# Second feed-forward of a macaron block on 8 cores: where norm and routing of its second chunk stand on VectorE, and how its last product is stored

## What was changed

Four things change, all in the second feed-forward.

1. Small steps (norm and routing of chunk 1) are taken only behind the low half of an expert, 6 at a time, and no longer between the high half and the low half. The norm still starts at expert 2 of chunk 0 but finishes at expert 4 instead of 3. Routing starts at expert 0 of chunk 1 instead of expert 7 of chunk 0, and finishes at expert 2 instead of 1.
2. The transposes, input product and gate product of chunk 1 come at experts 5, 6, 7 instead of 4, 5, 6, with what ScalarE and VectorE do for them.
3. As routing weights are there later, experts 0 and 1 of chunk 1 are both added at expert 2, and the routing rows go to TensorE at expert 3.
4. The last `down` of all writes its two tiles to two banks, finishes tile 0 first, and each tile is added and stored by itself.

```diff
-        ROUTE_AT = {(1, 0): 6, (1, 1): 1, (2, 0): 1, (2, 1): 2}
-        INPUT_BANKS = {..., (2, 1): (4, 7, 6)}
+        ROUTE_AT = {(1, 0): 6, (1, 1): 1, (2, 0): 1, (2, 1): 3}
+        INPUT_BANKS = {..., (2, 1): (5, 7, 6)}
+        INPUT_AT = {1: 4, 2: 5}
...
             def down(c, e):
+                last_of_all = (n, c, e) == (2, 1, EXPERTS - 1)
+                if last_of_all:
+                    wait_bank(pe, 7)
...
+                    by_tile = last_of_all and last == HT
+                    for ht, t in [(ht, t) for t in ts for ht in hts] if by_tile else [(ht, t) for ht in hts for t in ts]:
+                        b = 7 if last_of_all and t else 4 + s
...
+                        if by_tile and (t, ht) == (0, HT - 1):
+                            ins.then_inc(s_first_tile, 1)
...
-                    if c == 0 and 4 <= e <= 6:
-                        (pe_ffn_transposes, pe_ffn_hidden, pe_ffn_gate)[e - 4](pe, n, 1)
+                    if c == 0 and 0 <= e - INPUT_AT[n] <= 2:
+                        (pe_ffn_transposes, pe_ffn_hidden, pe_ffn_gate)[e - INPUT_AT[n]](pe, n, 1)
...
-                    if (n, c, e) in ((1, 0, 7), (2, 0, 6)):
+                    if (n, c, e) in ((1, 0, 7), (2, 0, 7)):
                         act_ffn_hidden_hi(act, n, 1)
...
-                    if (n, c, e) == (2, 0, 4):
+                    if (n, c, e) == (2, 0, 5):
                         act_ffn_transposed(act, 2, 1)
-                    if (n, c, e) in ((1, 0, EXPERTS - 1), (2, 1, 0)):
+                    if (n, c, e) in ((1, 0, EXPERTS - 1), (2, 1, 1)):
                         act_route_exp(act, n, 1)
...
                         dve.tensor_copy(hi, units).then_inc(f["hi_dve"], 1)
-                        advance(between, n_between)
...
             def add(c, e):
-                dve.wait_ge(f["dn_full"], q + 1)
+                if last_of_all:
+                    dve.wait_ge(s_first_tile, 1)
+                else:
+                    dve.wait_ge(f["dn_full"], q + 1)
...
+                    if last_of_all and k == 0:
+                        ins.then_inc(s_first_added, 1)
+                        dve.wait_ge(f["dn_full"], q + 1)
...
-                    pace = 3 * n
+                    pace = 3
...
-                        if c == 0 and e in (2, 3):
-                            pace = 5
+                        pace = 6
                         if (c, e) == (0, 7):
+                            dve_ffn_hidden_lo(dve, 2, 1)
+                        if (c, e) == (1, 0):
                             dve_ffn_gate(dve, 2, 1)
                             small = route_weights(dve, 2, 1)
-                        if (c, e) in ((0, 7), (1, 0)):
-                            pace = 4
+                        if (c, e) == (1, 1):
+                            pace = STEPS_TO_EXP - 6
...
-                    if (n, c, e) in (..., (2, 0, 3), (2, 1, 1)):
+                    if (n, c, e) in (..., (2, 0, 4), (2, 1, 2)):
                         finish(small)
-                    if (n, c, e) == (2, 0, 5):
+                    if (n, c, e) == (2, 0, 6):
                         dve_ffn_hidden(dve, 2, 1)
-                    if (n, c, e) == (2, 0, 6):
-                        dve_ffn_hidden_lo(dve, n, 1)
...
                         if (n, c, e) == (2, 1, 1):
                             add(0, EXPERTS - 1)
-                        add(c, e - 1)
+                        elif (n, c, e) == (2, 1, 2):
+                            add(1, 0)
+                            add(1, 1)
+                        else:
+                            add(c, e - 1)
...
-            for c, (t0, tiles) in enumerate(CHUNKS[2]):
-                sp.wait_ge(F[2]["added"], EXPERTS * (c + 1))
-                sp.dma_start(out[t0:t0 + tiles]..., X[:, t0:t0 + tiles, :]).then_inc(s_out, 16)
+            sp.wait_ge(F[2]["added"], EXPERTS)
+            sp.dma_start(out[first[0]:first[0] + first[1]]..., X[:, first[0]:first[0] + first[1], :]).then_inc(s_out, 16)
+            sp.wait_ge(s_first_added, 1)
+            sp.dma_start(out[last[0]], X[:, last[0], :]).then_inc(s_out, 16)
+            sp.wait_ge(F[2]["added"], 2 * EXPERTS)
+            sp.dma_start(out[last[0] + 1], X[:, last[0] + 1, :]).then_inc(s_out, 16)
```

More of the change, by code:

```diff
@@ L190, in build @@
         s_out = sem("stored")
+        s_first_tile, s_first_added = sem("last_first_tile_full"), sem("last_first_tile_added")
         def ffn_semaphores(n):
@@ L352, in normed @@
             return sum(tiles for _, tiles in CHUNKS[n][:c + 1])
-        ROUTE_AT = {(1, 0): 6, (1, 1): 1, (2, 0): 1, (2, 1): 2}
-        INPUT_BANKS = {(1, 0): (6, 7, 6), (1, 1): (4, 5, 6), (2, 0): (7, 7, 7), (2, 1): (4, 7, 6)}
+        ROUTE_AT = {(1, 0): 6, (1, 1): 1, (2, 0): 1, (2, 1): 3}
+        INPUT_BANKS = {(1, 0): (6, 7, 6), (1, 1): (4, 5, 6), (2, 0): (7, 7, 7), (2, 1): (5, 7, 6)}
+        INPUT_AT = {1: 4, 2: 5}
         PARTS = {1: ((0, 1, "act", "dve"), (1, 2, "act", "dve"), (2, 3, "act", "dve"), (3, 4, "act", "dve")),
@@ L452, in down @@
                     wait_part(pe, n, "lo", q, k)
[L453 to L461, removed]
+                    hts, ts = range(first, last), range(CHUNKS[n][c][1])
+                    by_tile = last_of_all and last == HT
+                    for ht, t in [(ht, t) for t in ts for ht in hts] if by_tile else [(ht, t) for ht in hts for t in ts]:
+                        b = 7 if last_of_all and t else 4 + s
+                        o, cols = bank[b][:, P * t:P * (t + 1)], slice(P * t, P * (t + 1))
+                        m_h, m_l = mid_hi[:, s, ht, cols], mid_lo[:, s, ht, cols]
+                        pe.matmul(o, m_h, w2_hi[:, e, ht, :], start=(ht == 0 and (t == 0 or last_of_all)), stop=False,
+                                  skip_group_check=True)
+                        pe.matmul(o, m_h, w2_lo[:, e, ht, :], start=False, stop=False, skip_group_check=True)
+                        ins = pe.matmul(o, m_l, w2_hi[:, e, ht, :], start=False, stop=(ht == HT - 1),
+                                        skip_group_check=True)
+                        if by_tile and (t, ht) == (0, HT - 1):
+                            ins.then_inc(s_first_tile, 1)
                 ins.then_inc(f["dn_full"], 1)
@@ L673, in add @@
                 for k in range(tiles):
-                    ins = dve.scalar_tensor_tensor(out=X[:, t0 + k, :], in0=bank[4 + e % 2][:, P * k:P * (k + 1)],
+                    b = 7 if last_of_all and k else 4 + e % 2
+                    ins = dve.scalar_tensor_tensor(out=X[:, t0 + k, :], in0=bank[b][:, P * k:P * (k + 1)],
                                                    scalar=route[:, t0 + k, e:e + 1], in1=X[:, t0 + k, :],
                                                    op0=ALU.mult, op1=ALU.add)
+                    if last_of_all and k == 0:
+                        ins.then_inc(s_first_added, 1)
+                        dve.wait_ge(f["dn_full"], q + 1)
                 ins.then_inc(f["added"], 1)
@@ L745, in ffn_dve @@
                         dve_fold_bias_lo(dve)
-                    if (n, c, e) in ((1, 0, 1), (1, 0, 3), (1, 1, 0), (1, 1, 2), (1, 1, 7), (2, 0, 3), (2, 1, 1)):
+                    if (n, c, e) in ((1, 0, 1), (1, 0, 3), (1, 1, 0), (1, 1, 2), (1, 1, 7), (2, 0, 4), (2, 1, 2)):
                         finish(small)
@@ L1419, in _ @@
             load_experts(3)
-            for c, (t0, tiles) in enumerate(CHUNKS[2]):
-                sp.wait_ge(F[2]["added"], EXPERTS * (c + 1))
-                sp.dma_start(out[t0:t0 + tiles].rearrange("t p d -> p t d"),
-                             X[:, t0:t0 + tiles, :]).then_inc(s_out, 16)
-            sp.wait_ge(s_out, 16 * len(CHUNKS[2]))
+            first, last = CHUNKS[2]
+            sp.wait_ge(F[2]["added"], EXPERTS)
+            sp.dma_start(out[first[0]:first[0] + first[1]].rearrange("t p d -> p t d"),
+                         X[:, first[0]:first[0] + first[1], :]).then_inc(s_out, 16)
+            sp.wait_ge(s_first_added, 1)
+            sp.dma_start(out[last[0]], X[:, last[0], :]).then_inc(s_out, 16)
+            sp.wait_ge(F[2]["added"], 2 * EXPERTS)
+            sp.dma_start(out[last[0] + 1], X[:, last[0] + 1, :]).then_inc(s_out, 16)
+            sp.wait_ge(s_out, 16 * 3)
         @block.gpsimd
```

## The program it belongs to

```python
x = x + 0.5 * ffn(layernorm(x))
x = x + attention(layernorm(x))
x = x + 0.5 * ffn(layernorm(x))          # the change acts here

def ffn(x):                               # D = 128, 8 experts, hidden 512, top 2
    t = x @ W_in + b_in
    probs = softmax(t @ W_gate + b_gate)
    topv, topi = top_k(probs, 2); topv = topv / sum(topv)
    route = zeros; route[token, topi] = topv
    mid = relu(einsum('nd,edh->neh', t, W1) + b1)      # all 8 experts are computed
    eout = einsum('neh,ehd->ned', mid, W2) + b2
    return einsum('ne,ned->nd', route, eout) @ W_out + b_out
```

## The kernel as it stood

| | kernel before |
|---|---|
| time, median of 3 | 297.33 us |
| the profiled execution's own time | 297.36 us |
| its span (slowest core, core 5) | 295.6 us |
| spans of the 8 cores | 288.0 to 295.6 us |
| busy: TensorE / VectorE / ScalarE / GpSimd | 255.0 / 229.4 / 193.4 / 102.7 us |
| VectorE's add of one tile of an expert (L674), mean of 96 | 342 ns |
| chain of waits, by engine | PE 48%, DVE 27%, ACT 8%, issue 6% |

### One profiled run, no edit

The page is one execution under the profiler, slowest core; times in us unless marked ns, Lnnn a source line. Parts: engine busy times, 40 slices in busy tenths (PEclk is TensorE's granted clock), DMA queues, the critical chain, the costliest instruction groups (busy, mean ns, idle before and its releaser), DMA issues.

```text
span 295.6 us, 7646 instructions; the slowest of 8 cores (288.0 to 295.6 us)
## 1 busy us (share of the span) xinstructions
PE 255.0 (86%) x2970; PEld 188.8 (64%) x2970; DVE 229.4 (78%) x672; ACT 193.4 (65%) x367; POOL 102.7 (35%) x113
## 2 busy tenths in 40 slices
PE   0599999999999999937899799799869998797993
PEld 0276877777767676514677566567647776675892
DVE  3436999988899999988777888988982078768673
ACT  2339999788998988527356354456526776386581
POOL 6332002000050063755999333334233034133341
PEclk9999999999999999968799999999968999999999
DMA  7992000000000000000000000000000000000000
GB/s 147 246 352 95 1 3 0 2 2 2 1 2 2 1 2 2 1 0 0 2 3 3 0 3 2 0 2 3 2 0 2 3 2 0 2 1 2 20 0 20
DMA packets 3219, 6.94 MB, mean 23 GB/s; under 512 B 240, under 2 KB 1904, under 8 KB 3184
## 3 DMA queue, kind: packets, MB, share of 16 engines
q1 hardware_dynamic: 3184, 6.45, 7.5%
HBM read 6.19 MB, written 0.26 MB: 22 GB/s over the span
## 4 chain that ended last, share of the span: by engine, by line
PE 48%; DVE 27%; ACT 8%; issue 6%; POOL 5%; DMA 4%; SPq 1%; ACTq 0%; DVEq 0%
PE PS L1200 5%; ACT shared L561 4%; PE PS L457 4%; DVE mid_lo L664 4%; PE PS L460 4%; PE PS L459 4%; DMA stage_km<-w 4%; PE PS L441 4%; PE PS L443 4%; PE PS L442 4%; PE PS L300 3%; PE PS L1182 3%; PE PS L1185 3%; POOL stage_km L947 2%; DVE mxp L1304 2%
## 5 line engine op out<-in xcount | busy, mean ns | idle before, releaser
L561 ACT ACTIVATE shared<-PS,par 128x512 f32<-128x512 f32 (+1 forms) x128 | 72.0, 591 | 13.0 <-PE PS L443 10.8
L457 PE MATMUL PS<-weights,mid_hi 128*128 128x128 bf16 x384 | 66.4, 219 | 6.5 <-DVE mid_lo L664 4.5
L1228 ACT ACTIVATE PT<-PS 128x512 f32<-128x512 f32 x80 | 45.1, 596 | 37.8 <-PE PS L1185 22.8
L460 PE MATMUL PS<-weights,mid_lo 128*128 128x128 bf16 x384 | 66.3, 219 | 0.0
L459 PE MATMUL PS<-weights,mid_hi 128*128 128x128 bf16 x384 | 66.3, 219 | 0.0
L664 DVE TENSOR_TENSOR mid_lo<-shared,mid_hi 128x512 bf16<-128x512 f32 x80 | 58.7, 742 | 4.9 <-ACT mid_hi L564 4.4
L564 ACT ACTIVATE mid_hi<-PS,par 128x512 bf16<-128x512 f32 x64 | 46.0, 719 | 0.0
L457 PEld LDWEIGHTS PS<-weights,mid_hi 128*128 128x128 bf16 x384 | 37.5, 98 | 10.7 <-issue 7.0
L441 PE MATMUL PS<-t_hi,weights 128*128 128x512 bf16 (+1 forms) x128 | 42.3, 331 | 0.4 <-ACT shared L561 0.4
L442 PE MATMUL PS<-t_lo,weights 128*128 128x512 bf16 (+1 forms) x128 | 42.2, 330 | 0.0
L443 PE MATMUL PS<-t_hi,weights 128*128 128x512 bf16 (+1 forms) x128 | 42.2, 330 | 0.0
(11 more groups left out here) (147 smaller groups left out, 486.3 us busy)
## 6 DMA issues: line engine op xcount, KB each, us to landing
stage_km<-w SPq DMA_DIRECT2D x8, 512.0 KB, 12.4
par<-p SPq DMA_DIRECT2D x1, 904.5 KB, 13.0
X<-x SPq DMA_DIRECT2D x2, 256.0 KB, 7.4
c<-k SPq DMA_DIRECT2D x1, 297.0 KB, 4.9
out<-X SPq DMA_DIRECT2D x2, 128.0 KB, 2.4
par<-p SPq DMA_DIRECT2D x1, 236.5 KB, 5.9
```

The source lines that it names most:

```text
L457: pe.matmul(o, m_h, w2_hi[:, e, ht, :], start=(ht == 0 and t == 0), stop=False, skip_group_check=True)
L460: ins = pe.matmul(o, m_l, w2_hi[:, e, ht, :], start=False, stop=(ht == HT - 1), skip_group_check=True)
L561: act.activation(units_of(n, c, q, ht, ht + 1)[:, 0, :], bank[ht][:, 0:width], ACT.Relu, bias=b1[:, HT * e + ht:HT * e + ht + 1]).then_inc ...
L1228: act.activation(PT[:, i % RING, :, :], bank[4 + i % 2].rearrange("p (j q) -> p j q", j=4), ACT.Exp).then_inc(a["exp_done"], 1)
```

## Forecast, written ahead of the run

TensorE bounds experts 4 to 6 of chunk 1; in the ten stages before, VectorE's small steps and handovers between engines set the pace. 1.0 + 1.0 - 0.9 + 0.4 = 1.5 us saved, 295.8 us, range 293.6 to 297.7.

## On the chip

Run time went up by 0.74%.

The changed kernel takes 299.80 us, the median of 5 runs (298.28 to 300.88); the kernel before, measured again beside it, takes 297.52 us (297.16 to 298.63). The ratio is 1.0074, with a 95% interval of 1.0037 to 1.0110: it is slower, by about 2.2 us. Executions in a slower state of the chip are left out of all ratios, so a ratio can differ a little from that of the two medians.

The account below looks back on a forecast made before the run.

Parts of the forecast that it names:

- Norm part: Experts 2 to 4 of chunk 0: `down` no longer waits for steps ahead of its low half; 8.97 to 8.0 us, 1.0 saved.
- slow as expected: Norm part: one small step taking 1.11 us instead of 0.16, expected again in one stage of two.
- Input part: Expert 4 of chunk 0 to 0 of chunk 1: norm's tail enters, eight routing steps leave; 14.47 to 13.5 us, 1.0 saved.
- Routing part: Chunk 1's experts 0 to 4: more routing here, `down` of experts 1 and 2 waits; 13.35 to 14.3 us, 0.9 lost.
- the waits for adds and for the bank: Chunk 1: `down` of expert 1 waits for a bank added behind six steps, expert 2's behind `finish`; within 0.9 us lost.
- The end: Behind the last product: one add of 0.34 us instead of two, and a store half as long; about 0.4 us saved.
- The strongest way to the other side: Routing part: both late-add waits, each after a 1.11 us slow step, cost 3 us; about 297.9 us; chance of slower 0.18.

## Afterwards

### Why the prediction was wrong

I forecast 295.8 us, 1.5 us faster, with a range up to 297.7. The kernel takes 299.8 us, ratio 1.0074. The main cause is the routing of chunk 1. VectorE's steps, now all behind the low half, delay the exponential on ScalarE and with it the ReLUs that stand behind it in ScalarE's order; the exponential starts 2.28 us after VectorE's cast to the high half of its expert instead of 1.15. With nothing but the steps moved behind the low half, the kernel before already becomes slower (ratio 1.0116, 1.0061 to 1.0171), and the exponential starts 1.87 us after the cast. With the exponential alone moved to the middle of the next expert, the changed kernel takes 296.72 us, ratio 0.9988 (0.9961 to 1.0015): the loss is gone. Not all of that is the shorter wait: of 1.95 us regained at full clock, 0.72 are in the stage that waited for the ReLUs and 1.10 in the next, where a small step slowed to 1.11 us no longer falls. The two were not separated. Behind the longer waits TensorE also runs at half clock: with the waits filled by products that are thrown away the ratio is 1.0026 instead of 1.0074, so 1.3 to 1.4 us of the time are the clock's. The two ratios' intervals overlap (0.9999 to 1.0053 and 1.0037 to 1.0110); the 1.31 us that the stages give is the firmer figure.

Below, a stage runs from one expert's cast to the next expert's, and "full clock" is a core whose TensorE clock did not fall. At full clock the parts add up to the 1.56 us lost: 0.70, 1.31 and 0.26 saved, 3.37 and 0.46 lost.

- Norm part (experts 2 to 4 of chunk 0), 1.0 us saved forecast: 0.70 measured (8.98 to 8.28 on every core). The mechanism was right: TensorE's wait for VectorE's low half at expert 3 fell from 2.9 to 1.8 us. With the steps moved behind the low half and nothing else, 0.33 of the 0.70 us was there. One small step was slow as expected (1.00 us); the forecast did not see that the kernel before had two such (1.11 us each), nor that a low half would now take 1.52 us instead of 0.69.
- Input part (expert 4 of chunk 0 to expert 0 of chunk 1), 1.0 us saved forecast: 1.31 at full clock (14.47 to 13.16), 2.03 in the mean of the cores. Routing steps left it (the stage from expert 7 to 0 falls from 4.07 to 2.16 us), the norm's tail entered it, and the stages of the transposes and the input product take 3.35 and 4.48 us, where they took 3.54 and 4.48 one expert earlier. The larger mean is half clock that went: the 14.47 us was that of core 5, and six of the eight cores needed 15.4 to 15.8.
- Routing part (experts 0 to 4 of chunk 1), 0.9 us lost forecast: 3.37 at full clock (13.34 to 16.71), 4.39 in the mean. This is the step that failed. I had counted the waits for adds and for the bank, and not ScalarE's order. At full clock, set against the stages of before that do the same work, expert 0 to 1 gains 0.70 us (3.37 for 4.07), expert 1 to 2 loses 1.13 (4.70 for 3.57, the exponential), expert 2 to 3 loses 1.97 (4.91 for 2.94: eight steps in it instead of three, one of them slow, 2.4 us where 0.5 stood), and the stages after are equal (3.72 and 3.11), one expert later. That shift is also why experts 4 to 7, which stood in the forecast at nothing, take 8.38 us instead of 7.92, and why the routing part alone looks worse than the sum.
- The end, 0.4 us saved forecast: 0.26 is there at the last add on every core (3.04 to 2.78 us behind the last cast). The shortest way from there to the end of a core's span is 2.10 us instead of 2.25, but up to 3.3 us before and 3.8 us after occur, and two stores of 64 KB landed 2.6 us after their issue on the slowest core, two of 128 KB 2.4 us before. What the split does to the time is under the noise: with the end alone changed the ratio is 1.0013 (0.9985 to 1.0041).
- The clock was in no term. TensorE's granted clock falls from 1.00 to 0.50, which is 1.2 instead of 2.4 GHz, on most cores after stretches in which it does next to nothing for 2 to 3 us, on two cores after one of 1.8 us. Before this cost 0.78 us in the mean (54.74 against 53.96), behind the wait at expert 3; after it costs 1.31 (56.83 against 55.52), behind the waits in the routing part. The change moved the long wait from one place to another and made it two.
- The strongest way to the other side, late adds and slow steps costing 3 us in the routing part for 297.9 us, had the place, the size at full clock (3.37 us) and a part of the cause: a step that takes 0.17 us took 1.11 in the stage from expert 2 to 3, and TensorE waited 2.0 us for a late add. It left out ScalarE's order and the clock.

The Trainium skill, PSUM — Partial Sum Buffer, section "Engine vs sequencer instructions", says that ScalarE's queue is strictly first in, first out. The trace agrees: ReLUs of expert 2 of chunk 1, whose products had been done for over 1 us, start 0.11 us after the start of the exponential that had waited 2.74 us.

The Trainium skill, TensorE: Matmul & The Clock Gate, section "What's actually happening", says that the array's clock is gated to 1.2 GHz or 2.4 GHz by how busy the engine was of late. The runs agree: the half clock in chunk 1 is there on all eight cores with the waits empty and on none with the waits filled.

### What to carry to other kernels

When small steps are moved between large ones, ask of each step who waits for it on another engine, and what stands behind that waiter in its queue: a tiny exponential at the wrong place in ScalarE's order held 0.8 us of ReLUs and all that follows them, and moving it by three operations was worth 2.5 us here, the moved place of a slow small step included. Read the stages on all cores before taking one core's duration into a sum, since the slowest core was one of two that had no half clock. A wait that is moved off one place has to be looked for in the next place where the same engine runs short of work, with its clock.

### What the runs showed of the hardware

Small VectorE operations of 0.16 us took up to 1.15 us when they met GpSimd's low half. VectorE, then GpSimd, kernel after, core 4:

```profile
267.17 1.11 DVE L636 SCALAR_TENSOR_TENSOR rtmp<-oh,logits 128x16 f32<-128x16 f32 x1
```

```profile
267.10 1.16 POOL L811 TENSOR_TENSOR mid_lo<-shared,mid_hi 128x512 bf16<-128x512 f32 x1 [1.88 <-ACT mid_hi L577]
```

They end at 268.28 and 268.26 us. A step that begins just after GpSimd's operation waits for its end; in the changed kernel this hit one step in expert 2 of chunk 0 (1.00 us), in expert 0 and in expert 2 of chunk 1 (1.11 and 1.15 us on core 4). In expert 2 it was L651 on two cores and L645 on the other six (1.11 us). A large operation was hit too: the low half of expert 3 of chunk 0 took 1.52 us on every core, where 0.69 is usual. Where the slow step falls differs between versions whose steps are the same, so it is part of what a move of steps costs or gains.

The Trainium skill, SBUF — State Buffer, section "Who interferes with whom", states that a VectorE operation with two inputs in SBUF, or a cast in its two-port mode, is blocked whole by a GpSimd operation that reads SBUF and started first. The trace agrees: the slow steps are two-input operations (L254, L636, L645) and a cast (L651).

The clock's fall was not the same on all cores for the same wait: at expert 3 of chunk 0 TensorE waits 2.9 us on each core of the kernel before, and the clock falls on six of eight; in the changed kernel it waits 1.8 us there, and the clock falls on two. The kernel before with nothing but its last product, add and store split, which differs only at its very end, had it on three of eight, so the mean from expert 4 of chunk 0 to expert 0 of chunk 1 was 14.89 instead of 15.26 us. A kernel that leans on such a wait has a time that depends on this.
